# Moving x and y1 in 128-token pieces in the first phase of a macaron transformer layer, with the Wq and Wo chunks in every third step

## The edit

x is loaded and y1 stored in pieces of one block (128 tokens, 512 KB) instead of a tile, with a semaphore for each quarter of each buffer. In step i of a loop over the 64 blocks SyncE waits for block i of y1, stores block i - 3, and loads block i + 8 into the place of block i - 4 once its store and its normalisation are done. The store of a tile of `u2` comes in the loop at i = 4k + 6. GpSimd loads the Wq chunks in steps 12, 15, ... 33 and the Wo chunks in steps 36, 39, ... 57, where it loaded them in steps 8 to 15 and 16 to 23. `BO` is loaded at i = 24, where it was loaded right behind the third tile of x. `Q0F` is loaded ahead of the last three stores of y1. VectorE waits for each block of x by itself.

```diff
--- before.py
+++ after.py
@@ -89,8 +89,8 @@
     s_wt1 = [sem(f"s_wt1_{i}") for i in range(4)]
     s_a2 = [sem(f"s_a2_{c}") for c in range(NCH)]
     s_wk, s_wv, s_wq, s_wo = sem("s_wk"), sem("s_wv"), sem("s_wq"), sem("s_wo")
-    s_x = [sem(f"s_x{i}") for i in range(3)]
-    s_y1st = [sem(f"s_y1st{i}") for i in range(3)]
+    s_x = [[sem(f"s_x{i}_{q}") for q in range(4)] for i in range(3)]
+    s_y1st = [[sem(f"s_y1st{i}_{q}") for q in range(4)] for i in range(3)]
     s_u2st = [sem(f"s_u2st{i}") for i in range(2)]
     s_y1ld = [sem(f"s_y1ld{i}") for i in range(3)]
     s_q0f = sem("s_q0f")
@@ -181,10 +181,24 @@
         return j + 4 if j < 2 else j + 5
 
     def sync_program(s):
-        def load_x(k):
-            s.dma_start(out=XR[k % 3].rearrange("p (sb d) -> p sb d", d=D),
-                        in_=x_d[k * TILE:(k + 1) * TILE, :].rearrange("(sb p) d -> p sb d", p=128),
-                        ).then_inc(s_x[k % 3], 16)
+        def load_x(b):
+            k, q = b // 4, b % 4
+            s.dma_start(out=XR[k % 3][:, D * q: D * q + D], in_=x_d[128 * b: 128 * b + 128, :],
+                        ).then_inc(s_x[k % 3][q], 16)
+
+        def store_y1(b):
+            k, q = b // 4, b % 4
+            s.wait_ge(v_y1, b + 1)
+            s.dma_start(out=y1sp[k][:, D * q: D * q + D], in_=XR[k % 3][:, D * q: D * q + D],
+                        ).then_inc(s_y1st[k % 3][q], 16)
+
+        def store_u2(k):
+            if k == 0:
+                s.wait_ge(a_t2, 4)
+            else:
+                for q in range(4):
+                    s.wait_ge(s_u2t[q], 16 * k)
+            s.dma_start(out=u2sp[k], in_=U2F[k % 2]).then_inc(s_u2st[k % 2], 16)
 
         for c in range(NCH):
             s.dma_start(out=A1F[c], in_=a1_d[128 * c: 128 * c + 128, :]).then_inc(s_a1[c], 16)
@@ -203,37 +217,41 @@
             if c == 3:
                 s.wait_ge(a_cast, 4)
                 s.wait_ge(v_cast, 8)
-                load_x(0)
+                for b in range(4):
+                    load_x(b)
         s.dma_start(out=ibf, in_=ibf_d).then_inc(s_ibf, 16)
         for n in ("bq", "bk", "bv"):
             s.dma_start(out=bcol[n], in_=bcol_d[n]).then_inc(s_bcol, 16)
         s.wait_ge(a_cast, NCH + 4)
         s.wait_ge(v_cast, 2 * NCH + 8)
-        load_x(1)
+        for b in range(4, 8):
+            load_x(b)
         s.dma_start(out=BF, in_=brow_d["bfn"].partition_broadcast(128)).then_inc(s_bf, 16)
         s.wait_ge(s_wv, 16)
-        load_x(2)
-        s.dma_start(out=BO, in_=brow_d["bo"].partition_broadcast(128)).then_inc(s_bo, 16)
-        for k in range(NT):
-            s.wait_ge(v_y1, 4 * (k + 1))
-            s.dma_start(out=y1sp[k], in_=XR[k % 3]).then_inc(s_y1st[k % 3], 16)
-            if k == NT - 1:
-                s.wait_ge(s_u2st[0], 16)
-                for i in range(2):
-                    s.dma_start(out=Q0F[i], in_=u2sp[0][:, 2 * D * i: 2 * D * i + 2 * D]).then_inc(s_q0f, 16)
-            if k == 0:
-                s.wait_ge(a_t2, 4)
-            else:
-                for q in range(4):
-                    s.wait_ge(s_u2t[q], 16 * k)
-            s.dma_start(out=u2sp[k], in_=U2F[k % 2]).then_inc(s_u2st[k % 2], 16)
-            if k + 3 < NT:
-                s.wait_ge(s_y1st[k % 3], 16 * (k // 3 + 1))
-                if k == 0:
-                    s.wait_ge(g_n2, 4)
+        for b in range(8, 12):
+            load_x(b)
+        for i in range(NB):
+            s.wait_ge(v_y1, i + 1)
+            if i >= 3:
+                store_y1(i - 3)
+            f = i - 4
+            if f >= 0 and f + 12 < NB:
+                s.wait_ge(s_y1st[(f // 4) % 3][f % 4], 16 * (f // 12 + 1))
+                if f < 4:
+                    s.wait_ge(g_n2, f + 1)
                 else:
-                    s.wait_ge(a_n2, 4 * k)
-                load_x(k + 3)
+                    s.wait_ge(a_n2, f - 3)
+                load_x(f + 12)
+            if i % 4 == 2 and i >= 6:
+                store_u2((i - 6) // 4)
+            if i == 24:
+                s.dma_start(out=BO, in_=brow_d["bo"].partition_broadcast(128)).then_inc(s_bo, 16)
+        s.wait_ge(s_u2st[0], 16)
+        for i in range(2):
+            s.dma_start(out=Q0F[i], in_=u2sp[0][:, 2 * D * i: 2 * D * i + 2 * D]).then_inc(s_q0f, 16)
+        for b in range(NB - 3, NB):
+            store_y1(b)
+        store_u2(NT - 1)
 
         def load_y1(k):
             s.dma_start(out=XR[yslot(k)], in_=y1sp[k]).then_inc(s_y1ld[yslot(k)], 16)
@@ -242,7 +260,8 @@
             s.dma_start(out=U2F[k % 2], in_=u2sp[k]).then_inc(s_u2ld[k % 2], 16)
 
         for i in range(3):
-            s.wait_ge(s_y1st[i], 16 * ((NT + 2 - i) // 3))
+            for q in range(4):
+                s.wait_ge(s_y1st[i][q], 16 * ((NT + 2 - i) // 3))
         for i in range(2):
             s.wait_ge(s_u2st[i], 16 * (NT // 2))
         s.wait_ge(a_n2, NB - 4)
@@ -342,10 +361,10 @@
                 rstd_ln1(b)
             for b in due(lead_s2, j):
                 rstd_ln2(b)
-            if 8 <= j < 8 + NCH:
-                load_chunk(W3, wq_d, j - 8, s_wq)
-            elif 8 + NCH <= j < 8 + 2 * NCH:
-                load_chunk(W4, wo_d, j - 8 - NCH, s_wo)
+            if j >= 12 and j % 3 == 0 and j < 12 + 3 * NCH:
+                load_chunk(W3, wq_d, (j - 12) // 3, s_wq)
+            elif j >= 12 and j % 3 == 0 and j < 12 + 6 * NCH:
+                load_chunk(W4, wo_d, (j - 12) // 3 - NCH, s_wo)
 
         def norm3(b):
             m, r = mv[2][b % 4], rs[2][b % 4]
@@ -1028,8 +1047,7 @@
             return XR[yslot(b // 4)][:, D * (b % 4): D * (b % 4) + D]
 
         def stats1(b):
-            if b % 4 == 0:
-                v.wait_ge(s_x[(b // 4) % 3], 16 * (b // 12 + 1))
+            v.wait_ge(s_x[(b // 4) % 3][b % 4], 16 * (b // 12 + 1))
             v.wait_ge(v_s1, b)
             moments(xrows(b), bst[0], mv[1][b % 4])
             v.drain()
```

## The program it belongs to

```python
def ffn(x):   return tanh(x @ W @ A1 @ A2 + bias)
def attn(x):
    Q, K = elu(x @ Wq + bq) + 1, elu(x @ Wk + bk) + 1
    V = x @ Wv + bv
    KV, Ksum = sum_over_tokens(K * V), sum_over_tokens(K)     # per sequence and column
    out = (Q * KV / (Q * Ksum + 1e-6)) @ Wo + bo
    return gelu(out)

x = x + 0.5 * ffn(layernorm(x))      # gives y1
x = x + attn(layernorm(x))
x = x + 0.5 * ffn(layernorm(x))
# x is [32, 2048, 1024] float32, every weight [1024, 1024] float32
```

## The kernel as it stood

| | |
|---|---|
| time before, median of 3 runs | 1446.55 us (1444.16 to 1450.78) |
| profiled execution | 1451.21 us; its slowest core's span 1449.5 us |
| spans of the cores | 1431.8 to 1449.5 us |
| PE (TensorE matmul) busy | 1402.8 us, 97% |
| DVE (VectorE) busy | 1166.5 us, 80% |
| ACT (ScalarE) busy | 821.9 us, 57% |
| POOL (GpSimd) busy | 356.9 us, 25% |
| DMA queue q1 (SyncE's issues) | 181.46 MB, 36.5% of 16 engines |
| DMA queue q10 (the transposes) | 47.47 MB, 20.1% of 16 engines |

### Profiler output for the unedited kernel

The page is one execution under the profiler, slowest core; times in us unless marked ns, Lnnn a source line. Parts: engine busy times, 40 slices in busy tenths (PEclk is TensorE's granted clock), DMA queues, the critical chain, the costliest instruction groups (busy, mean ns, idle before and its releaser), DMA issues.

```text
span 1449.5 us, 22591 instructions; the slowest of 8 cores (1431.8 to 1449.5 us)
## 1 busy us (share of the span) xinstructions
PE 1402.8 (97%) x6488; PEld 628.8 (43%) x6488; DVE 1166.5 (80%) x2040; ACT 821.9 (57%) x1153; POOL 356.9 (25%) x410
## 2 busy tenths in 40 slices
PE   6999899999999999999999999999999999999997
PEld 2443344444444444444444444444444444444443
DVE  3578778788788998888755788888888888888888
ACT  2345343454445444545465777667677767677773
POOL 0121112122121121222100233322333333223333
PEclk9999999999999999999999999999999999999999
DMA  9898578898967676564370525555644454554425
GB/s 268 226 195 234 144 181 186 181 200 192 182 197 201 196 184 163 158 196 105 99 247 30 158 76 160 153 150 171 174 130 126 148 158 153 160 175 151 141 88 153
DMA packets 228217, 238.75 MB, mean 165 GB/s; under 512 B 194816, under 2 KB 194816, under 8 KB 220032
## 3 DMA queue, kind: packets, MB, share of 16 engines
q1 hardware_dynamic: 32576, 181.46, 36.5%
q10 hardware_dynamic: 191136, 47.47, 20.1%
q0 software_dynamic: 4384, 8.39, 4.2%
HBM read 114.34 MB, written 83.89 MB: 137 GB/s over the span
## 4 chain that ended last, share of the span: by engine, by line
PE 71%; DMA 7%; DVE 7%; issue 5%; ACT 3%; DVEq 2%; ACTq 2%; SPq 1%; POOL 1%; POOLq 0%
PE pp L416 33%; PE pp L586 14%; PE pp L609 14%; PE pp L440 10%; DMA W<-Wv 2%; DMA uf<-u 2%; DVEq L1021 1%; DMA xr<-A 1%; ACTq L724 1%; DMA xr<-Wt 1%; DVE bst L1019 1%; DVE bst L1020 1%; DVE er L1075 1%; DVE xr L1056 1%; DMA xr<-x 1%
## 5 line engine op out<-in xcount | busy, mean ns | idle before, releaser
L416 PE MATMUL pp<-u2f,W 128*128 128x512 bf16 x3008 | 669.7, 379 | 8.1 <-ACT rr L779 3.0
L416 PEld LDWEIGHTS pp<-u2f,W 128*128 128x128 bf16 x3008 | 293.9, 98 | 365.7 <-issue 14.0
L440 PE MATMUL pp<-Mb,uf 128*128 128x512 bf16 x1024 | 234.1, 382 | 9.7 <-DMA uf<-u 9.7
L609 PE MATMUL pp<-Mb,uf 128*128 128x512 bf16 x1024 | 228.9, 379 | 4.7 <-DMA uf<-u 1.9
L586 PE MATMUL pp<-W 128*128 128x512 bf16 x960 | 209.8, 379 | 0.9 <-DVE W L1169 0.9
L440 PEld LDWEIGHTS pp<-Mb,uf 128*128 128x128 bf16 x1024 | 100.3, 98 | 131.8 <-issue 15.2
L750 ACT ACTIVATE nb<-rs 128x1 f32<-128x1 f32 x60 | 17.7, 294 | 243.9 <-issue 199.3
L609 PEld LDWEIGHTS pp<-Mb,uf 128*128 128x128 bf16 x1024 | 97.9, 98 | 131.9 <-issue 18.5
L353 POOL TENSOR_SCALAR rs<-mv 128x1 f32<-128x1 f32 x64 | 31.1, 486 | 456.6 <-DVE mv L1022 454.6
L586 PEld LDWEIGHTS pp<-W 128*128 128x128 bf16 x960 | 93.9, 98 | 114.3 <-issue 1.4
L297 POOL TENSOR_TENSOR rs<-rs,c_mhalf 128x1 f32<-128x1 f32 x64 | 63.0, 984 | 324.6 <-DVE rs L1036 324.6
(11 more groups left out here) (71 smaller groups left out, 1530.5 us busy)
## 6 DMA issues: line engine op xcount, KB each, us to landing
xr<-x SPq DMA_DIRECT2D x16, 2048.0 KB, 12.5
y1sp<-xr SPq DMA_DIRECT2D x16, 2048.0 KB, 7.5
xr<-y1sp SPq DMA_DIRECT2D x16, 2048.0 KB, 10.0
out<-xr SPq DMA_DIRECT2D x63, 512.0 KB, 2.9
u2sp<-u2f SPq DMA_DIRECT2D x16, 1024.0 KB, 4.7
u2f<-u2sp SPq DMA_DIRECT2D x15, 1024.0 KB, 12.6
xr<-A SPq DMA_DIRECT2D x16, 512.0 KB, 15.4
xr<-Wt SPq DMA_DIRECT2D x8, 256.0 KB, 11.9
```

Source lines behind the costliest of these rows:

```text
L416: ins = t.matmul(out=bank, lhsT=w[:, D * d + 128 * c: D * d + 128 * c + 128], rhs=fm[:, TILE * d: TILE * d + TILE], start=(d == 0), stop=( ...
L440: ins = t.matmul(out=F1PAIR(b)[:, 512 * h: 512 * h + 512], lhsT=UF[b % 4][:, 128 * c: 128 * c + 128], rhs=Mb[:, D * c + 512 * h: D * c + 5 ...
L609: ins = t.matmul(out=fpair(k, q)[:, 512 * h: 512 * h + 512], lhsT=UF[b % 4][:, 128 * c: 128 * c + 128], rhs=Mb[:, D * c + 512 * h: D * c + ...
```

## A guess before measuring

TensorE was taken as the limit from about 400 us, with transfers causing the losses before. Terms of 3 + 7 + 3 = 13 us off core 0 were counted as 10 us off the kernel: 1437 us, range 1429 to 1445.

## Measured

Run time went down by 0.95%.

| | before | after |
|---|---|---|
| median of 6 runs each, us | 1449.61 (1444.16 to 1452.92) | 1432.67 (1429.61 to 1442.78) |
| ratio, with its 95% interval | | 0.9905 (0.9881 to 0.9929) |
| spans of the cores, profiled execution | 1431.8 to 1449.5 | 1424.2 to 1428.8 |
| q1 (SyncE's issues) | 181.46 MB, 36.5% | 181.47 MB, 37.6% |
| q10 (the transposes) | 47.47 MB, 20.1% | 47.47 MB, 21.5% |

The change made the kernel about 1% faster, by 17 us between the medians and by 14 us by the ratio. The bytes are the same. In the profiled executions the fastest core's span fell by 7.6 us and the slowest core's by 20.7 us: the spread between the cores went from 17.7 to 4.6 us. A single core can still fall behind: in one of the six runs after, of 1442.78 us, one core took 1441.1 us and the other seven 1424.7 to 1429.1 us.

The account below looks back on a forecast made before the run.

Parts of the forecast that it names:

- TensorE is the limit from 400 us on, and nothing can be gained there: From 400 to 700 us TensorE is busy 300.00 us with 1392 matmuls, and nothing the change moves can help.
- The losses of 110 to 400 us are transfers' doing: On core 0, 103 matmuls or 22 us are lost from 110 to 400 us; transfers end those losses, mostly avoidable.
- the first term: At the start, VectorE can begin block 8 once its 512 KB are there, a quarter of x's load: 3 us.
- the second term: Transposes meet short pieces: about half of two long ones (11.71 and 10.18 us) and the smaller stalls go, 7 us.
- The third: Weight chunks spread out to 700 us: core 0's losses from 200 to 400 us, 9 us, shrink by a third, 3 us.
- That the terms add up: Savings of 3, 7 and 3 us sum to 13 us off core 0, counted as 10 us off the kernel.
- The way to a slower kernel: Pieces in every step delay every transpose; stalls recur beyond 400 us, some ten steps by 1 us: 1456 us; slower 0.07.
- short pieces instead of 4 MB together: A transpose beside x and y1 traffic meets short pieces, taking long transposes and smaller stalls down by 7 us.
- The slack of x's loads: x's loads stay five steps ahead, each step 48 matmuls or 10.3 us.

## Afterwards

### Why the predicted time was right, and which steps missed

The main cause of the measured outcome is two moves together, neither of which gives anything in the kernel's time alone. x and y1 spread over the steps remove what TensorE lost from 110 to 200 us; the weight chunks in every third step keep the spread traffic from stalling single cores later. With the chunks alone moved the ratio was 0.9988 (0.9967 to 1.0009), with everything but the chunks moved 1.0001 (0.9964 to 1.0038), with both 0.9905 (0.9881 to 0.9929). "Everything but the chunks" includes the later store of u2, which was not tried by itself. In the profiled executions each move has its own stretch (uf holds the turned blocks of normalised x, u2f those of normalised y1); the cells are the range over the eight cores. Missing matmuls are counted against 4.64 per us, the rate of a TensorE that waits for nothing.

| | tiles, chunk in every step (before) | only the chunks in every third step | only x and y1 spread | both (the change) |
|---|---|---|---|---|
| matmuls missing, 110 to 200 us | 25 to 61 | 35 to 75 | 0 to 4 | 0 to 12 |
| matmuls missing, 200 to 400 us | 0 to 40 | 0 to 11 | 0 to 155 | 0 to 2 |
| transpose into uf, median us, 90 to 200 us | 5.7 to 9.4 | 5.7 to 9.0 | 3.1 to 4.5 | 3.1 to 3.6 |
| the same, 200 to 400 us | 6.5 to 7.5 | 4.0 to 4.8 | 6.9 to 12.5 | 4.1 to 5.0 |
| the same, 490 to 670 us | 3.1 to 3.3 (no chunks left) | 4.4 to 5.4 | 3.1 to 3.9 (no chunks left) | 3.9 to 5.1 |

- **TensorE is the limit from 400 us on, and nothing can be gained there: held.** It ran 1392 matmuls from 400 to 700 us before and after.
- **The losses of 110 to 400 us are transfers' doing: held.** On core 0 they were 103 matmuls, 22 us; after, 3 are missing (counted by weight loads). Transposes into uf, from 110 to 420 us, took 7.5 us at the median on core 0 before and 3.7 us on core 1 after.
- **The forecast of 1437 us, with 1432.67 measured: the sum was too small, and the mis-sized terms are the second and the third.** On core 0 the first term (VectorE gets block 8 earlier, 3 us) has 18 matmuls more by 110 us, 3.9 us, beside it. VectorE's wait for x, 4.4 us on core 0 before, is gone on every core, but that this gave the 3.9 us isn't shown: with tiles still loaded and only the later weight chunks moved, core 0 had 12 of these 18 as well, and with the pieces issued four at a time the wait was gone too and the kernel no faster. The second (two long transposes and smaller stalls, 7 us) came to 60 more from 110 to 200 us, 12.9 us. The third (the weight chunks, 3 us) has 36 + 4 = 40 more from 200 to 400 us, 8.6 us. Sum 25.4 us, where 13 were forecast; the span of core 0 fell by 24.7 us. That the kernel's time came out near 1437 us all the same is partly luck. The forecast took 10 us off 1446.55 us, and the kernel gained 14 us by the ratio and not 25, because the other cores had lost less: the fastest one's span fell by 7.6 us.
- **What the second term left out is the clock.** Before, core 0 did 355 matmuls from 110 to 200 us in 80.63 us busy, 0.227 us each, at a mean granted clock of 0.94, partly at the lower of the two levels (1.2 instead of 2.4 GHz); at 0.2155 us each they take 76.5 us. So 4.1 us of the loss were matmuls that ran slower after TensorE had stood idle: from 150 to 160 us it was busy for 3.93 us, and from 160 to 170 us it did 39 matmuls at a granted clock of 0.82, where the next 10 us have 48 at 1.00. With the idle time gone, the granted clock from 110 to 200 us was 1.00 on core 0.
- **That the terms add up was the step that failed.** The kernel is as slow as its slowest core, which either the loss at the start or the later one can set, and the spreading made the later one larger where the chunks stayed dense. With the chunks alone moved, the slowest core had only 11 matmuls missing from 200 to 400 us but 75 from 110 to 200 us, 16 us. With the spreading alone the start was cured (414 of 417 matmuls from 110 to 200 us on the slowest core) and 155 matmuls, 33 us, were missing from 200 to 400 us, where no core had lost more than 40 in the profiled execution before, while another core of the same execution lost none. So the chunks, forecast at 3 us, are worth nothing measurable beside tiles, and beside pieces the step from 1.0001 to 0.9905, 14 us.
- **The way to a slower kernel (pieces in every step delay every transpose, so that stalls recur beyond 400 us) named the wrong transfers.** From 490 to 670 us a transpose into uf took 3.1 to 3.3 us at the median with tiles and 3.1 to 3.9 us with pieces in every step, where no chunks ran; it took 4.4 to 5.4 us with tiles and a chunk in every third step. It is the chunks that delay it there, and after the change (3.9 to 5.1 us) no matmul was lost to that. What does stall cores is pieces and a weight chunk together in every step: the transposes then took 8.1 us from 200 to 400 us on a core that lost nothing, and 12.5 us on one that lost 33 us. Moved to steps 36 to 51, the dense chunks took the stalls along: 130 matmuls, 28 us, missing from 490 to 620 us on the slowest core and none from 200 to 490 us, ratio 0.9978 (0.9942 to 1.0013).
- **Smaller pieces were not what counted; when they are issued was.** The forecast spoke of "short pieces instead of 4 MB together" and did not tell the two apart. With the same pieces issued four at a time at the tile's old moment the ratio was 1.0030 (0.9993 to 1.0067) and a transpose still took 7.2 us at the median at the start. BO's move gave nothing either: alone 0.9992 (0.9962 to 1.0021), and the whole change without it 0.9897 (0.9856 to 0.9938).
- **The slack of x's loads, put at five steps, was enough.** From 80 to 720 us VectorE waited for no load of x on any core after the change.

The share of time that the transposes' packets took from 200 to 400 us tells most of this: 31.9% for 40527 packets with the whole change, 46.1% for 41213 with a chunk in every step and x and y1 spread, 37.1% for 40804 in the kernel before. The Trainium skill (DMA: Bandwidth & Descriptors, "Queues, rings and completion order") says that each DMA engine takes the queues that have work in turn, one packet from each. By that rule a queue of many small packets, here, as the profile counts them, 191136 for 47.47 MB, about 248 bytes each, is slowed by each further queue that has work, rather than by its bytes. The traces agree in direction: the 16 chunks are 4.2 MB of some 40 MB moved from 200 to 400 us, and the transposes took 8.1 us beside them on a core without a stall instead of 4.4 us. No run here varied the number of queues at the same bytes, so the rule itself isn't shown.

Left open: which core stalls differs from trace to trace, and nothing in the traces says why (with the chunks dense, the medians of two cores of one execution were both 8.4 us, and one lost 70 matmuls and the other none); whether the spreading of the stores or that of the loads counts more wasn't tried, nor was the later store of u2.

### What to carry to other kernels

When short, latency-bound transfers (here the transposes) share the DMA engines with bulk traffic, look at their time from issue to landing, not at the share of the engines: here spreading x and y1 over the steps took it from 8.1 to 3.5 us on core 0 from 90 to 200 us, and spreading the weight chunks from 7.5 to 4.5 us from 200 to 400 us. A further stream in every step can take that back and more, so spread all of them, the one-off weight loads too. On several cores the time is the slowest core's: a part of a change that removes one of two losses, or cures most cores and stalls a few, may show nothing by itself, and the per-core windows show it where the kernel's time does not.

### What the runs showed of the hardware that was not expected

- The same program delayed the transposes of one core much more than those of another. With x and y1 spread and a chunk in every step, transposes into uf took 8.1 us on a core that lost nothing (span 1423.9 us) and 12.5 us on one with a span of 1459.2 us, in the same execution; there single transposes into u2f took 17.25 and 20.30 us.
- With the stall TensorE's mean granted clock fell to 0.91 from 300 to 400 us on that core: 350 matmuls took 79.45 us busy, 0.227 us each against 0.2155 us, about 4 us more on top of the idle time.
- Few bytes of weight chunks delay the transposes more than many bytes of x and y1 in pieces. From 490 to 670 us, pieces in every step with no chunks left them at 3.1 to 3.9 us (tiles: 3.1 to 3.3 us); a chunk of 256 KB in every third step beside tiles, 1.6 MB of some 30 MB in that stretch, made it 4.4 to 5.4 us.
